# Sixteen rounds with at most four graph heads each: the graph stage's buffers move to the last tiles, and its edge mask is made at a round's end

### What is the reference?

```python
x = x + graph_attention(layernorm(x), adj, W, a, gamma, beta)   # 4 heads of 32, mask adj > 0, then layernorm
x = x + product_key_attention(layernorm(x), ...)                # 8 heads of 128, causal
x = x + adj_mix(layernorm(x), adj, H_v)                         # softmax(adj * score) @ x
x = x + expert_mlp(layernorm(x), ...)                           # 32 experts, argmax router
# product_key_attention: per token and head, 16 of 16384 rows
q = (x @ Wq) * 128 ** -0.5
scores, idx = top_k(sim, 16)            # on two halves, then 16 of the 16 x 16 sums
k = sum(softmax(scores) * keys_table[idx]);  v = sum(softmax(scores) * values_table[idx])
out = softmax(causal(q @ k.T)) @ v @ Wo
```

### What was edited?

The extra steps of rounds 1 to 4 are gone: rounds 1 to 13 hold four heads each, rounds 14 and 15 none. `h_all` and `masked_dst` move to tiles 15 and 14, the mask to the value half of tile 13, `adj_next` to the value half of tile 12 and the key half of tile 13, whose writers wait for the last mask. The space for `dst3` comes from two index buffers in place of three, from `cand` laid over `sims`, and from Hv being loaded only at the last stage. The mask of the next graph tile is made in the "end" item after a tile's last head, not in the closing of that tile.

```diff
@@ plan_steps
     def graph(g, fetch):
         add("graph", fetch, (1, 3), g=g)
         count["heads"] += 4
-        add("end", [0, 0, 0], (1,), g=g, k=None)
+        add("end", [0, 0, 0], (1,), g=g, k=None, hide=g + 1)
...
-            add("end", end, (1,), g=g_end if close else None, k=k_end)
+            hide = g_end + 1 if g_end is not None and g_end + 1 < tiles else None
+            add("end", end, (1,), g=g_end if close else None, k=k_end, hide=hide)
...
-        extra = 1 <= n <= 4
-        counts = [[1, 0, 1], [1, 1, 0], [1, 1, 0], [1, 1, 1]] if extra else [[1, 0, 1], [1, 1, 1], [1, 1, 1], [1, 1, 1]]
-        if extra:
-            step([1, 0, 1], g=g)
-            g += 1
+        counts = [[1, 0, 1], [1, 1, 1], [1, 1, 1], [1, 1, 1]]
@@ buffers
-        last3 = kv[:, T - 3:T, :].rearrange("p t n -> p (t n)")
-        h_all = last3[:, 0:N]
-        masked_dst = last3[:, 2048:2048 + N]
-        edge_hide = last3[:, 4096:5120].bitcast(BF16)[:, 0:N]
-        dst3 = last3[0:96, 5120:6144].bitcast(BF16)[:, 0:N]
+        h_all = kv[:, T - 1, 0:N]
+        masked_dst = kv[:, T - 2, 0:N]
+        edge_hide = kv[:, T - 3, 1024:2048].bitcast(BF16)
         xnT_all = kv[:, T - 4, 0:N]
-        adj_next = kv[:, T - 4, 0:N]
+        adj_next = kv[:, T - 4:T - 2, :].rearrange("p t n -> p (t n)")[:, 1024:1024 + N]
+        dst3 = sb("dst3", [96, N], BF16)
...
-        wT = sb("wT", [P, 3, P])
-        idxT = sb("idxT", [P, 3, P], U32)
+        wT = sb("wT", [P, 2, P])
+        idxT = sb("idxT", [P, 2, P], U32)
...
-        cand = sb("cand", [P, 2, K * K])
+        cand = sims[:, :, :].rearrange("p (e a) n -> p e (a n)", e=2)
...
-        hv_b = sb("hv_b", [P, P])
         wq_pair = sb("wq_pair", [P, 2 * P])
+        hv_b = wq_pair[:, 0:P]
@@ tail_sync
+            sp.wait_ge(q_made, STEPS * T)
+            sp.dma_start(hv_b, Hv.rearrange("d o -> (d o)").partition_broadcast(P)).then_inc(hv_in, 16)
@@ sync engine
+                        if r == T - 4:
+                            sp.wait_ge(hide_ready, T)
                         sp.dma_start(kv[:, r, H * P:2 * H * P], v_dram[r * P:(r + 1) * P, :]).then_inc(v_in, 16)
...
             def close_graph(g):
-                if g + 2 < T:
-                    sp.wait_ge(hide_ready, g + 2)
-                    sp.dma_start(adj_next, adj[(g + 2) * P:(g + 3) * P, :]).then_inc(adj_in, 16)
                 sp.wait_ge(x1_made, g + 1)
                 sp.dma_start(x1_dram[g * P:(g + 1) * P, :], x1[:, :]).then_inc(x1_out, 16)
+            def load_edges(g):
+                if g < T:
+                    sp.wait_ge(hide_ready, g)
+                    sp.dma_start(adj_next, adj[g * P:(g + 1) * P, :]).then_inc(adj_in, 16)
...
                 if it["kind"] == "end":
+                    if it["hide"] is not None:
+                        load_edges(it["hide"] + 1)
@@ scalar engine
+                    if G == GROUPS * (T - 3):
+                        act.wait_ge(hide_ready, T)
...
-                    after(act, rows_used, 4 * GROUPS * (k - 2))
+                    after(act, rows_used, 4 * GROUPS * (k - 1))
@@ vector engine, pick_pairs, close_graph, end
-                rest = lambda e: sims[:, 2 * e:2 * e + 2, :].rearrange("p a n -> p (a n)")
+                rest = lambda e: scratch[:, e * K * K:(e + 1) * K * K]
...
-                if g + 1 < T:
-                    dve.wait_ge(adj_in, 16 * (g + 1))
-                    dve.tensor_scalar(edge_hide, adj_next, 0.0, HIDE, ALU.is_le, ALU.mult).then_inc(hide_ready, 1)
...
+                if it["hide"] is not None:
+                    dve.wait_ge(adj_in, 16 * it["hide"])
+                    dve.tensor_scalar(edge_hide, adj_next, 0.0, HIDE, ALU.is_le, ALU.mult).then_inc(hide_ready, 1)
                 fetch(it["fetch"][0])
```

More of the change, by code:

```diff
@@ L231, in build_network @@
         fast_bent = [kv[:, 4 + h, 0:N] for h in range(GH)]
-        iota_i = cand[:, 0, 0:P].bitcast(I32)
+        iota_i = o_sb[:, 0, :].bitcast(I32)
         dst_parts = sums_sb[:, :, :].rearrange("p b n -> p (b n)")
@@ L247, in build_network @@
         rb_sb = code_tile[:, E:2 * E]
-        sel_expert = cand[0:E, :, :].rearrange("p a n -> p (a n)").bitcast(BF16).rearrange("p (c n) -> p c n", c=EC)
+        sel_expert = dst3[0:E, 0:EC * P].rearrange("p (c n) -> p c n", c=EC)
         x3 = ring_flat[:, 0:512].rearrange("p (j n) -> p j n", j=4)
@@ L286, in build_network @@
             sem("mid_" + n) for n in "xt adj hide x1 x1out xn1 xn1T xn1Tin x1back x2 x2out".split()]
-        t_w, t_sel, t_x2, t_adj0, t_adj1, t_out = [
-            sem("last_" + n) for n in "w sel x2 adj0 adj1 out".split()]
+        hv_in, t_w, t_sel, t_x2, t_adj0, t_adj1, t_out = [
+            sem("last_" + n) for n in "hv w sel x2 adj0 adj1 out".split()]
         score_rows, score_shown, score_in, mix_logit, mix_exp, mix_turned, mix_copied, mix_summed, x3_made = [
@@ L414, in tail_vector @@
             dve.drain()
+            dve.wait_ge(hv_in, 16)
             weighted = att_p[:, 0:N].rearrange("p (t n) -> p t n", n=P)
             dve.tensor_tensor(weighted, xn1T[:, :, :],
-                              hv_b[:, :].rearrange("p (o n) -> p o n", o=1).to_broadcast([P, T, P]), ALU.mult)
+                              hv_b.rearrange("p (o n) -> p o n", o=1).to_broadcast([P, T, P]), ALU.mult)
             dve.drain()
@@ L511, in _ @@
             sp.dma_start(beta_b[:, :], beta.partition_broadcast(P)).then_inc(c_mem, 16)
-            sp.dma_start(hv_b[:, :], Hv.rearrange("d o -> (d o)").partition_broadcast(P)).then_inc(c_mem, 16)
             sp.dma_start(b1_sb[:, :], b1).then_inc(c_mem, 16)
@@ L626, in _ @@
                         pool.indirect_dma_start(ring[:, slot, i, :], None, kv_table,
-                                                bass.IndirectOffsetOnAxis(idxT[:, r % 3, u:u + 1], 0))\
+                                                bass.IndirectOffsetOnAxis(idxT[:, r % 2, u:u + 1], 0))\
                             .then_inc(row_in[slot], 16)
@@ L1041, in end @@
                     act.wait_ge(codes_turned, k + 1)
-                    after(act, rows_used, 4 * GROUPS * (k - 2))
-                    act.activation(wT[:, k % 3, :], turn[1][:, 0:P], ACT.Copy)
-                    act.activation(idxT[:, k % 3, :], turn[1][:, P:2 * P], ACT.Copy).then_inc(idx_ready, 1)
+                    after(act, rows_used, 4 * GROUPS * (k - 1))
+                    act.activation(wT[:, k % 2, :], turn[1][:, 0:P], ACT.Copy)
+                    act.activation(idxT[:, k % 2, :], turn[1][:, P:2 * P], ACT.Copy).then_inc(idx_ready, 1)
                 fetch(it["fetch"][0])
@@ L1143, in _ @@
             dve.sem_inc(c_sd_sb, 1)
-            dve.wait_ge(c_mem, 64)
+            dve.wait_ge(c_mem, 48)
             dve.wait_ge(c_d3, 1)
@@ L1153, in weight_group @@
                     .rearrange("p t (k c) -> p t k c", k=4)[:, :, :, 0:H]
-                w = wT[:, r % 3, 16 * q:16 * q + 16].rearrange("p (k t o) -> p t k o", k=4, o=1)
+                w = wT[:, r % 2, 16 * q:16 * q + 16].rearrange("p (k t o) -> p t k o", k=4, o=1)
                 dve.tensor_tensor(dst, w.to_broadcast([P, 4, 4, H]),
```

### Where does the old version spend its time?

One profiled execution on the slowest core, in us unless ns is written; L12 is line 12 of the kernel. 1 busy time (PEld: TensorE's weight loads), 2 busy tenths in 40 slices (PEclk: granted clock), 3 DMA queues, 4 the chain that ended last, 5 costly groups with the idle time before them and its releaser, 6 DMA issues.

```text
span 3282.0 us, 42226 instructions
## 1 busy us (share of the span) xinstructions
PE 2180.5 (66%) x14008; PEld 1507.6 (46%) x14066; DVE 1779.5 (54%) x6185; ACT 1041.6 (32%) x1966; POOL 1995.3 (61%) x2078
## 2 busy tenths in 40 slices
PE   5255555656666666767676868686867676856776
PEld 4134443434344444545454645554645454534555
DVE  3737373555547565656565746565646363125444
ACT  3133232323233333333333424342423232323333
POOL 0066766676676777777777777767677777740000
PEclk8677676677778787879887978897988787977888
DMA  2033433343343434343434343434343434341110
GB/s 58 15 103 96 132 109 114 107 119 115 96 139 91 139 109 139 109 139 110 139 110 136 108 132 106 137 103 122 95 120 109 126 103 124 109 121 68 58 58 20
DMA packets 164633, 348.21 MB, mean 106 GB/s; under 512 B 38816, under 2 KB 91712, under 8 KB 160192
## 3 DMA queue, kind: packets, MB, share of 16 engines
q0 software_dynamic: 98624, 269.62, 28.6%
q1 hardware_dynamic: 65792, 75.90, 7.2%
HBM read 333.83 MB, written 11.53 MB: 105 GB/s over the span
## 4 chain that ended last, share of the span: by engine, by line
PE 33%; DVE 25%; POOL 18%; issue 10%; ACT 8%; DVEq 3%; DMA 2%; SPq 0%; ACTq 0%; POOLq 0%
POOL ring L626 18%; PE acc L705 11%; PE turn L696 5%; PE wide L812 4%; DVE kv L1172 3%; PE rowsum L677 2%; DMA ring<-in_kv_table,idxT 2%; ACT att_p L962 2%; ACT pt_sb L910 2%; PE wide L756 2%; DVE att_m L1200 2%; DVE pos L1243 1%; DVE sims L1235 1%; PE wide L755 1%; DVE pos L1237 1%
## 5 line engine op out<-in xcount | busy, mean ns | idle before, releaser
L626 POOL DMA_INDIRECT ring<-in_kv_table,idxT x2048 | 1984.7, 969 | 927.2 <-issue 603.1
L705 PE MATMUL acc<-kv,pt_sb 128*128 128x128 f32 x3968 | 605.5, 306 | 111.0 <-ACT pt_sb L910 110.5
L705 PEld LDWEIGHTS acc<-kv,pt_sb 128*128 128x128 f32 x3968 | 548.8, 215 | 160.1 <-ACT pt_sb L910 160.1
L677 PE MATMUL rowsum<-ring,w_block 128*32 128x256 f32 x4096 | 342.2, 441 | 358.3 <-DMA ring<-in_kv_table,idxT 353.1
L910 ACT ACTIVATE pt_sb<-turn 128x512 f32<-128x512 f32 (+2 forms) x608 | 327.6, 562 | 411.1 <-PE turn L696 410.4
L812 PE MATMUL wide<-kv,qT 128*128 128x512 f32 (+3 forms) x576 | 279.9, 623 | 129.0 <-DVE gs L1172 88.2
L677 PEld LDWEIGHTS rowsum<-ring,w_block 128*32 128x32 f32 x4096 | 104.5, 117 | 560.6 <-DMA ring<-in_kv_table,idxT 400.1
L1200 DVE TENSOR_REDUCE att_m<-wide 128x1 f32<-128x128 f32 (+14 forms) x120 | 147.0, 1225 | 205.5 <-PE wide L812 200.1
L696 PE MATMUL turn<-ident,kv 128*128 128x128 f32 x1280 | 210.1, 304 | 64.7 <-ACT kv L386 24.5
L696 PE MATMUL turn<-ident,att_p 128*128 128x128 f32 x960 | 166.6, 310 | 110.1 <-ACT kv L924 98.0
L812 PEld LDWEIGHTS wide<-kv,qT 128*128 128x128 f32 x576 | 116.2, 219 | 267.7 <-issue 267.7
(11 more groups left out here) (228 smaller groups left out, 3184.5 us busy)
## 6 DMA issues: line engine op xcount, KB each, us to landing
kv<-in_adj SPq DMA_DIRECT2D x32, 1024.0 KB, 5.0
ring<-in_kv_table,idxT POOLq DMA_INDIRECT x2048
wq_pair<-in_Wq SPq DMA_DIRECT2D x64, 128.0 KB
v_dram<-sums_sb SPq DMA_DIRECT2D x128, 64.0 KB
kv<-v_dram SPq DMA_DIRECT2D x16, 512.0 KB, 4.1
att_p<-in_Wo SPq DMA_DIRECT2D x16, 512.0 KB, 5.5
xt<-in_x SPq DMA_DIRECT2D x16, 64.0 KB
x_dram<-x SPq DMA_DIRECT2D x16, 64.0 KB, 2.0
```

Of the source, the lines that this page charges most:

```text
L626: pool.indirect_dma_start(ring[:, slot, i, :], None, kv_table, bass.IndirectOffsetOnAxis(idxT[:, r % 3, u:u + 1], 0))\
L677: mm = pe.matmul(rowsum[32 * k:32 * k + 32, 0:ROW], w_block[:, at:at + 32], ring[:, slot, k, :], start=(tk == 0), stop=(tk == 3))
L705: mm = pe.matmul(dst, pt_sb[:, q % 2, b * P:(b + 1) * P], rhs(4 * q + b), start=(q + b == 0), stop=(q == len(widths) - 1 and b == widths[q ...
```

### How long did it take before?

| | before |
|---|---|
| median of 3 runs | 3284.72 us |
| profiled execution | 3283.77 us, span 3282.0 us |
| PE / DVE / ACT / POOL busy | 2180.5 / 1779.5 / 1041.6 / 1995.3 us |
| granted TensorE clock, mean | 0.799 |
| chain that ended last | PE 33%, DVE 25%, POOL 18%, issue 10%, ACT 8% |

### What was predicted before the run?

The prediction took GpSimd's gathers to bound the changed rounds, at about 162 us each. It summed 3284.7 - 63 + 18 = 3240 us, said 3239 because the earliest rounds have less attention, and gave a range of 3220 to 3261.

### What happened to the run time?

Faster: a run takes 1.6% less time than it did.

The changed kernel took 3235.12 us (median of 4 runs, 3231.3 to 3239.11); the kernel before took 3287.15 us in the same comparison (median of 4). The ratio is 0.9843, with a 95% interval of 0.9817 to 0.9869: about 52 us less. The profiled execution after took 3231.3 us, span 3229.6 us.

What follows compares the result with a forecast made beforehand.

Steps and rivals of the forecast that it cites:

- large terms: Gain of 63 us in rounds 1 to 4 and loss of 18 us in rounds 13 and 14.
- A floor of 162 us per round, set by the transfers: Each round, reciprocal to reciprocal, issues 128 GpSimd gathers of 1.26 us, so it cannot go below about 162 us.
- Rounds 1 to 4 become like round 5, a gain of 63 us: Without extra steps, rounds 1 to 4 fall from 722.1 us to 4 x 164.8 = 659.2 us.
- The reason given for it, that GpSimd stops while the extra head and its closing run: In rounds 1 to 4 the four-quad ring makes GpSimd stop during the serial extra head and its mid-round close.
- The four heads come back in round 13, a loss of 18 us over rounds 13 and 14: Round 13 rises to about 184 us, round 14 shrinks to 160; together they go from 326.3 to about 344.
- Buffers, mask, two index slots and the late Hv load, 0 to 2 us: Mask moved, not added; index slot still free a round early; Hv load hidden in last stage: 0 to 2 us together.
- The danger named, that each moved head costs its 18 us in full in round 13: Strongest opposing case: round 13 full of TensorE work, heads cost 74 us, early rounds return only 40; about 3319 us.

### Why was the prediction right in its total and half right in its cause?

**The main cause.** GpSimd issues the gathers one after the other, and four rounds of them take about 650 us when nothing holds it. Before the change it stood still for 74.5 us in rounds 1 to 4, because the ring of four slots was full; after it, for 2.1 us, and those rounds fell from 722.1 to 656.9 us. Most of that came from where in a round TensorE takes the gathered rows, not from the missing head. A round takes its rows in 16 pairs, and the extra step had been given two of them at the price of one in each of the two middle steps. With five heads and the extra step kept, and only two pairs per round moved from the round's end into its two middle steps, the kernel took 3241.28 us against 3279.31 us, 38.0 of the change's 52 us. With the head taken out of the extra step and given to round 13, but the pairs dealt as before, it took 3270.98 us, only 8.3 us less than before: rounds 1 to 4 gained 24.2 us, and rounds 13 and 14 gave 14.2 of them back.

The forecast was 3239 us and the changed kernel took 3235.12. Both of its large terms were on the careful side, the gain by 2 us and the loss by 5; part of that is hidden because the kernel before took 3287.15 us in the comparison with the change, and the sum of the prediction starts from 3284.7.

**A floor of 162 us per round, set by the transfers: held.** Every kernel that was run, less its stops, took 646 to 655 us for four rounds, 161 to 164 us each. A transfer is busy for 0.95 us and the next begins 0.30 us later. The floor is one of 128 transfers, and the marks do not enclose exactly 128 in every round: round 13 of the kernel before, at 158.1 us, lies below 162 because only 123 transfers begin in it, and round 4 has 133. The Trainium skill's page "DMA: Bandwidth & Descriptors", section "SWDGE vs HWDGE vs iDMA", says that for such transfers a core of GpSimd computes the descriptors in software. The trace agrees in that the gathers fill GpSimd's own time, 1984.7 us busy before.

**Rounds 1 to 4 become like round 5, a gain of 63 us: held,** 65.2 us measured.

**The reason given for it, that GpSimd stops while the extra head and its closing run: this step failed in part.** The stops were there, but not while the extra head ran. In round 2 of the kernel before GpSimd ran on through the extra step, which takes two pairs for some 18 us of other work. It stopped for 15.63 us later, in a middle step that had two pairs instead of three and was followed by the closing of a graph tile (its mask and norm). TensorE took no rows for 31.9 us there, while the ring holds about 20 us of transfers. The closing was named rightly, as the smaller part: with the pairs dealt evenly and the closings left in place the longest stretch was still 23.6 us, and 19.3 of the remaining 23.8 us of full-ring stops fell right behind closings; with the closings gone but two pairs in the middle steps there were eight stretches of up to 23.0 us. Only with both gone did none pass 20 us. The deal of pairs was in the diff, yet the prediction took the sum from a neighbouring round and never asked which of the differences between the rounds carried it. At the same deal the fifth head with its closing is worth 30.7 us with uneven pairs (728.6 - 697.9) and 21.1 us with even ones (681.2 - 660.1) in four rounds; the deal is worth 37.8 us with four heads (697.9 - 660.1) and 40.9 us with five (722.1 - 681.2). Each of these comes from one profiled execution of each kernel, and two executions with the same plan differed by 6.5 us. No run moved the closing without the head.

**The four heads come back in round 13, a loss of 18 us over rounds 13 and 14: right in kind, 5 us too large.** It was 12.5 us (326.3 to 338.8). The mis-sized term is round 13, expected at 184 us and measured at 177.9; round 14 was expected at 160 and took 160.9. Round 13 grew by 19.8 us and round 14 shrank by 7.3; some 6 us of either are only a shift of the mark between them, as 128 and 123 transfers begin in them after the change, and 123 and 128 did before. The stops tell the same: GpSimd's waits for the ring in the two rounds rose from 10.2 to 22.9 us, by 12.7. The growth from one attention tile more, which the 184 us allowed for, was 1.4 us after the change (176.5 for round 12, 177.9 for round 13).

**Buffers, mask, two index slots and the late Hv load, 0 to 2 us: held, as far as the times can tell.** The new buffers with the old plan took 3279.81 us against 3279.31 us, ratio 1.0006 (0.9995 to 1.0017).

**The danger named, that each moved head costs its 18 us in full in round 13: did not come.** GpSimd stood still for only 22.9 of the 338.8 us of rounds 13 and 14, so it still set the pace of most of them, and four heads cost 12.5 us there and not 74. Rounds 1 to 4 gave back 65.2 us and not 40.

### What carries over to other kernels?

Where a slow producer fills a shallow ring and the consumer takes from it at fixed places between other work, look at the producer's waits for a free slot before counting the consumer's work: the places should be spread so that no stretch of other work is longer than what the ring holds (here about 20 us). Here spreading the takes alone, a change of two lists, cut such stretches from nine to three and gave 38 of 52 us. When a comparison with a neighbouring stretch gives the right size, list everything by which the two stretches differ; the size doesn't say which difference made it. A change that moves work between stretches is summed over both, and the price at the receiving end was here the rise in the bounding engine's stops (12.7 us), not the duration of the work.

### What did the runs show of the hardware?

GpSimd's pace of gathering hardly changed with anything around it: the median transfer was 946 ns busy in every round read of all six kernels, and the gap 0.30 us, while TensorE's granted clock went from 0.70 to 0.89 of full speed between rounds. A wait of the gathers for a ring slot shows as idle time of GpSimd, not as a slower transfer. The Trainium skill's page "DMA: Bandwidth & Descriptors", section "Anatomy of one DMA — SWDGE (gpsimd) path", says that a semaphore wait is taken by the issuing sequencer before dispatch and never by the DMA engines; the stop of 15.63 us ahead of a transfer of 0.94 us agrees with it.
